# Attention operands of a four-layer transformer kernel: one transpose per tile with row copies by DMA, maxima of 8 heads placed by a DMA, and weighting grouped by 4 heads

## The chip, the cores and the metric

The kernel runs on the eight cores of one Trainium2 chip. All cores run the same program. Each core computes one tile of 128 output rows and keeps all its intermediate data on chip. The metric is the device time in microseconds (us) of the slowest core.

In the text PE is the matrix engine (TensorE), PEld its weight loads, DVE the vector engine, ACT the scalar engine, POOL the general engine (GpSimd) and SP the engine that issues all DMAs here. PSUM is the memory that PE writes its results to. It has eight banks of 512 float32 columns.

## The reference, cut to what matters

Two sequences of 512 tokens with 144 channels go through four transformer blocks. Each block modulates its input by a conditioning vector (shift, scale and gate, from one matrix product), then does attention with 16 heads of 9 channels, then an MLP with 576 hidden channels. The blocks differ in their norm, block 1 and block 3 also normalise each head of the queries and keys, and block 2 has four experts, of which the best two are mixed per token.

```python
h = _modulate(_ln(x), sh_msa, sc_msa)
qkv = (h @ w_qkv + b_qkv).reshape(B, N, 3, nh, hd).transpose(2, 0, 3, 1, 4)
q, k, v = (qkv[0], qkv[1], qkv[2])
attn = jax.nn.softmax(jnp.einsum('bhqd,bhkd->bhqk', q, k) * hd ** (-0.5), axis=-1)
o = jnp.einsum('bhqk,bhkd->bhqd', attn, v).transpose(0, 2, 1, 3).reshape(B, N, C)
x = x + g_msa[:, None, :] * (o @ w_proj + b_proj)
```

## The kernel before, in words

**Tiles and layers.** A core takes the whole sequence of its token in four tiles of 128 rows (t = 0 to 3), rolled so that its own tile is tile 0. Layers 0, 1 and 2 are computed for all four tiles. Layer 3 has queries for tile 0 alone, but needs the keys and values of all four.

**Steps.** The work is a list of named steps, each with parts on one or more engines. A planner (`dependencies`, `plan`) orders the steps of each engine once, from a table of lengths (`PARTS`) and offsets (`HEAD_START`). The engines then run these fixed orders and wait for each other by semaphores. What a step waits for therefore also holds everything that stands behind it in the order of its engine.

**From the projection to the operands.** For each tile, `qkv` and `qkv_tail` (L766, L768) project the normed input into one PSUM bank, `WIDE`. To keep float32 accuracy with bf16 operands, every query and key value is split into three bf16 parts (high, middle, rest). A dot product of 9 channels becomes one of 81 pairs of parts. The tensors `q_parts` and `k_parts` hold these 81 values for each head, each part written three times (padded to 96). ACT writes the first part (L868, L869, L876, L880), `split_k` on DVE (L1134 to L1136) and `split_q` on POOL (L1201 to L1203) write the others.

**Rows.** PE then turns these parts so that the 96 values lie on partitions: `rows_k` and `rows_q` (L781) do four heads at a time, by one matmul with the identity for each head. So each tile has four `rows_k` and four `rows_q` of 4 matmuls. DVE copies a `rows_k` from PSUM to `k_rows` (L1141), ACT a `rows_q` to `q_rows` (L884).

**Scores, maxima, exponentials.** `max` (L667) computes the scores of one head against all keys, and DVE reduces them to a maximum (L974). After four heads, `max_split` splits the maxima into two bf16 parts (L982, L983), `max_rows` turns them by four matmuls of 2 columns (L674), and ACT copies them into two more rows of `q_rows` (L802). These rows meet two rows of minus ones in `k_rows`, so the next score product comes out with the maximum already subtracted. `exp` (L687) computes these scores for four heads and one tile of keys, and ACT takes the exponential into one of `RING` = 6 buffers `probs` (L810). `pv` (L701) then weights the values with that one buffer: 4 heads side by side in the array, one 32-column strip each.

**Early and late keys.** For tile 0 of each layer the work is done in two parts, for key tiles 0 to 2 first (`max_early`) and for key tile 3 when it is there (`max_late`). The parts are scaled and added by DVE.

**After attention.** `out_copy`, `turn_out`, `oT` and `proj` give the projected output, then come the norm, `fc1`, `fc2` and `add` (per expert in layer 2). The result of the last tile is what the next layer's last keys wait for.

**Loads.** SP issues all loads in a written order. Layers 1 and 2 are loaded after POOL has cleared the `tail` tensors (L1207, after the last `split_q` of layer 0), the weights of layer 3 after layer 0 has used its own. The tensors `tail` and `ada_tail` hold the last 16 rows of each weight and its bias, 17 rows.

## Time and profile before

| | us |
|---|---|
| runs of the kernel | 522.44, 522.75, 523.68 (median 522.75) |
| span of the profiled execution, slowest core (core 0) | 523.7 |
| the profiled execution's own time | 523.7, the span: nothing lies around it |
| spans of the eight cores | 511.5 to 523.7 |
| PE busy | 449.9 (86% of the span) |
| DVE busy | 355.0 (68%) |
| ACT busy | 301.8 (58%) |
| POOL busy | 99.2 (19%) |

The profile is that of one execution, on its slowest core. A busy PE is one whose pipeline holds something; it isn't PE at its peak. The chain of work that ended last follows the last instruction back to what released it, step by step, so its shares say which engine and line the end waited for. A matmul in float32 stands in the trace as two instructions, so a weighting step of 4 matmuls is 8 instructions of line 701.

### The profile page before, as it was taken

How to read it: one execution, taken by the hardware profiler on the slowest of the kernel's cores; microseconds unless marked ns; L12 is line 12 of the kernel's file. 1: busy time of each engine (PE TensorE's matmuls, PEld its weight loads, DVE VectorE, ACT ScalarE, POOL GpSimd, SP SyncE). 2: the span in 40 equal slices, each digit the busy share in tenths (PEclk: the TensorE clock that was granted, in tenths of full speed). 3: DMA queues.
4: the chain of work that ended last, by engine and by line, in shares of the span. 5: the costliest groups of instructions: out<-in, count | busy, mean ns of one | idle time of the engine just before them, and what ended most of it. 6: DMA issues, size and time to landing. Idle time of an engine off the chain costs nothing.

```text
span 523.7 us, 12236 instructions; the slowest of 8 cores (511.5 to 523.7 us)
## 1 busy us (share of the span) xinstructions
PE 449.9 (86%) x4698; PEld 317.7 (61%) x4698; DVE 355.0 (68%) x934; ACT 301.8 (58%) x641; POOL 99.2 (19%) x106
## 2 busy tenths in 40 slices
PE   1476999999999889999998779999999998778845
PEld 1254666776787656666666546567677696664424
DVE  3468758768664678477786589886876767776621
ACT  1245657667663476366776558847675675535611
POOL 2266000004346241000022201000000422202000
PEclk9979879999885799589999899999999999998956
DMA  7000910000000200000000000000000000000000
GB/s 198 25 1 1 275 49 1 2 3 3 1 2 1 88 31 3 1 2 1 2 3 1 2 0 3 1 2 1 1 3 1 2 1 1 3 0 1 1 1 6
DMA packets 2511, 9.48 MB, mean 18 GB/s; under 512 B 524, under 2 KB 1164, under 8 KB 2307
## 3 DMA queue, kind: packets, MB, share of 16 engines
q1 hardware_dynamic: 2456, 8.71, 5.7%
q8 instruction: 39, 0.64, 0.5%
q14 instruction: 16, 0.13, 0.1%
HBM read 8.64 MB, written 0.07 MB: 17 GB/s over the span
## 4 chain that ended last, share of the span: by engine, by line
PE 71%; DVE 16%; ACT 6%; issue 4%; DMA 2%; POOL 1%; SPq 0%; DVEq 0%; ACTq 0%; POOLq 0%
PE ps L701 11%; PE ps L626 10%; PE ps L687 9%; PE ps L667 8%; PE ps L627 8%; PE ps L756 6%; PE ps L781 4%; PE ps L674 3%; DVE mx L974 3%; PE ps L766 3%; PE ps L768 3%; DMA tail<-in_tail 2%; PE ps L710 2%; PE ps L622 1%; DVE k_rows L1141 1%
## 5 line engine op out<-in xcount | busy, mean ns | idle before, releaser
L974 DVE TENSOR_REDUCE mx<-ps 128x1 f32<-128x512 f32 (+1 forms) x208 | 129.2, 643 | 39.8 <-PE ps L667 38.8
L810 ACT ACTIVATE probs<-ps 128x512 f32<-128x512 f32 x208 | 116.6, 593 | 33.1 <-PE ps L687 30.3
L667 PE MATMUL ps<-k_rows,q_rows 96*128 96x512 bf16 (+1 forms) x208 | 77.0, 393 | 12.8 <-DVE k_rows L1141 7.5
L701 PE MATMUL ps<-probs,v_unit 128*32 128x128 f32 x1664 | 82.0, 290 | 1.8 <-ACT probs L810 1.6
L687 PE MATMUL ps<-q_rows,k_rows 98*128 98x128 bf16 x832 | 79.0, 227 | 4.0 <-ACT q_rows L802 1.7
L687 PEld LDWEIGHTS ps<-q_rows,k_rows 98*128 98x128 bf16 x832 | 57.4, 101 | 29.1 <-issue 9.1
L1182 POOL TENSOR_TENSOR rstd<-var,half 128x1 f32<-128x1 f32 x29 | 16.2, 559 | 302.3 <-DVE var L1035 227.8
L1087 DVE SCALAR_TENSOR_TENSOR hid<-hid,hid_x 128x640 f32<-128x640 f32 x50 | 41.2, 826 | 29.5 <-ACT hid L850 23.0
L626 PE MATMUL ps<-hT,main 128*128 128x128 f32 (+1 forms) x250 | 55.5, 306 | 4.7 <-ACT hT_tail L830 4.3
L802 ACT ACTIVATE q_rows<-ps 2x512 bf16<-2x512 f32 x68 | 40.1, 589 | 29.0 <-PE ps L674 28.1
L1141 DVE TENSOR_SCALAR k_rows<-ps 96x512 bf16<-96x512 f32 x64 | 43.4, 682 | 19.1 <-PE ps L781 18.5
L701 PEld LDWEIGHTS ps<-probs,v_unit 128*32 128x32 f32 x1664 | 40.7, 111 | 23.1 <-issue 10.2
L627 PE MATMUL ps<-hT_tail,tail 128*128 128x128 f32 (+1 forms) x250 | 51.4, 289 | 0.0
L626 PEld LDWEIGHTS ps<-hT,main 128*128 128x128 f32 (+1 forms) x250 | 37.7, 193 | 14.5 <-ACT hT_tail L830 5.3
L1189 POOL TENSOR_TENSOR hrstd<-hvar,half 128x16 f32<-128x16 f32 x13 | 37.8, 2905 | 43.7 <-DVE hvar L1113 23.3
L756 PE MATMUL ps<-main,hid 128*128 128x144 f32 x250 | 39.0, 303 | 7.5 <-issue 4.5
L667 PEld LDWEIGHTS ps<-k_rows,q_rows 96*128 96x128 bf16 x208 | 20.2, 101 | 36.3 <-DVE mx L974 16.7
L884 ACT ACTIVATE q_rows<-ps 96x512 bf16<-96x512 f32 x52 | 29.9, 586 | 18.9 <-PE ps L781 18.4
L756 PEld LDWEIGHTS ps<-main,hid 128*128 128x128 f32 x250 | 33.9, 198 | 11.2 <-issue 6.4
L627 PEld LDWEIGHTS ps<-hT_tail,tail 128*128 128x128 f32 (+1 forms) x250 | 39.5, 195 | 0.0
L781 PE MATMUL ps<-identb,k_parts 128*96 128x128 bf16 x256 | 28.6, 241 | 7.9 <-DVE k_parts L1136 4.9
L828 ACT ACTIVATE hT<-ps,mod 128x128 f32<-128x128 f32 x29 | 13.4, 461 | 37.2 <-PE ps L623 21.6
(167 smaller groups left out, 642.5 us busy)
## 6 DMA issues: line engine op xcount, KB each, us to landing
main<-in_main SPq DMA_DIRECT2D x1, 2666.0 KB, 22.5
main<-in_main SPq DMA_DIRECT2D x3, 720.0 KB, 11.5
ada<-in_ada SPq DMA_DIRECT2D x4, 432.0 KB
main<-in_main SPq DMA_DIRECT2D x4, 216.0 KB
X<-in_x SPq DMA_DIRECT2D x1, 288.0 KB, 7.6
ada_tail<-in_ada_tail SPq DMA_DIRECT2D x4, 57.4 KB
tail<-in_tail SPq DMA_DIRECT2D x3, 76.5 KB
tail<-in_tail SPq DMA_DIRECT2D x1, 191.5 KB
```

The costliest lines, as they stand in the source:

```text
L626: pe.matmul(o, lhs, rhs, start=True, stop=False)
L627: return pe.matmul(o, lhs_tail, rhs_tail, start=False, stop=True)
L667: pe.matmul(bank[:, 0:width], q_rows[0:MROW, h, tile_cols(t)], keys[0:MROW, h, 0:width], start=True, stop=True).then_inc(max_psum, 1)
L687: last = pe.matmul(bank[:, i * P:(i + 1) * P], k_rows[l % 2][0:KROWS, g * G + i, tile_cols(kt)], q_rows[0:KROWS, g * G + i, tile_cols(t)], ...
L701: last = pe.matmul(ps[OC * i:OC * (i + 1), OUTB, g * P:(g + 1) * P], v_unit[l % 2][:, kt, g * G + i, :], probs[:, n % RING, i, :], start=( ...
L756: last = pe.matmul(ps[:, DVEB, 0:C], hid[:, hidden_buffer(l, t, e), c, :], w["w2"][:, e, c, :], start=(c == 0), stop=(c == FC - 1))
L781: last = pe.matmul(bank[0:MROW, i * P:(i + 1) * P], parts[:, g * G + i], identb[:], start=True, stop=True)
L802: act.activation(group_rows(q_rows, MROW, KROWS, t, g), ps[MROW:KROWS, ACTB].rearrange("p (h q) -> p h q", h=G), ACT.Copy).then_inc(act_re ...
L810: act.activation(flat(probs[:, n % RING]), ps[:, KEYB + bank % 2], ACT.Exp).then_inc(key_read, 1)
L974: dve.tensor_reduce(mx[:, t, part, step[3]:step[3] + 1], scores[:, 0:width], AX.X, ALU.max).then_inc(max_read, 1)
L1087: dve.scalar_tensor_tensor(out=m, in0=m, scalar=1.0, in1=flat(hid_x[:, b]), op0=ALU.add, op1=ALU.mult).then_inc(hid_inner if kind == "inne ...
L1141: dve.tensor_scalar(group_rows(k_rows[l % 2], 0, MROW, *step[2:]), ps[0:MROW, MAXB + n % 2].rearrange("p (h q) -> p h q", h=G), 1.0, None, ...
```

## The change: what it does

**Rows by one transpose and copies.** `split_k` and `split_q` now write each part once, into `parts` (27 values per head, four heads side by side: 108 columns). `rows_k` and `rows_q` become one step per tile with 4 PE transposes of 108 columns, for all 16 heads, into bf16 PSUM. DVE (keys) or ACT (queries) copies 108x512 values to `k_flat` or `q_flat`. SP then issues three DMAs that each write 27 of the 81 rows of `k_rows` or `q_rows`, which gives the threefold repetition. `max` waits for these DMAs (`q_placed`, `k_placed`).

**Maxima.** `max_split` and `max_rows` take 8 heads at a time. PE transposes one 128x128 tile, ACT copies 16x128 values to `mx_moving`, and SP issues a DMA that writes them into the two rows of `q_rows`. The first `exp` of these heads waits for it (`max_moved`).

**Weighting.** `pv` is one step for four heads and all key tiles (16 matmuls; `pv_early` 12 and `pv_late` 4 for tile 0). `RING` is 8.

**Smaller edits.** ACT no longer copies queries and keys of layers 0 and 2 to `qk`: DVE subtracts straight from PSUM, and the bank `WIDE` is held until it has. The 17-row loads become one of 16 rows and one of 1 row. SP loads `X` first, and the loads of layers 1 and 2 no longer wait for `split_q`. The load of layer 3 is a step in SP's order. The last layer projects no queries for tiles 1 to 3. The chunk of `fc1` with 64 columns is computed with 128.

```diff
-MROW = -(-PAIRS // 32) * 32
+MROW = PAIRS
...
-RING = 6
+RING = 8
+PACK = 4
+FLAT = SPLIT * HD * PACK
...
-        q_rows = sb("q_rows", [P, H, L], BF16)
+        q_rows = sb("q_rows", [P, NT, H, P], BF16)
...
+        q_flat, k_flat = (sb(n, [FLAT, 2, H * P // PACK], BF16) for n in ("q_flat", "k_flat"))
...
-        mx_parts = sb("mx_parts", [P, NT, 2, H, 2], BF16)
+        mx_parts = sb("mx_parts", [P, 2, NH2, P], BF16)
+        mx_moving = sb("mx_moving", [2 * HALF, 2, NH2, P], BF16)
...
+        def flat_rows(rows, t):
+            return rows[0:MROW, t].rearrange("r (a g) q -> r a (g q)", a=PACK)
...
-                sp.dma_start(W[l]["tail"][0:ONE + 1], a[f"tail{l}"]).then_inc(qkv_in[l], 16)
+                columns = slice(0, W[l]["loaded"])
+                sp.dma_start(W[l]["tail"][0:TAIL, columns], a[f"tail{l}"][0:TAIL]).then_inc(qkv_in[l], 16)
+                sp.dma_start(W[l]["tail"][ONE:ONE + 1, columns], a[f"tail{l}"][ONE:ONE + 1]).then_inc(qkv_in[l], 16)
...
+            for step in order["SP"]:
+                kind, l = step[0:2]
+                if kind == "rows_q":
+                    t = step[2]
+                    sp.wait_ge(key_read, use(KEY_BANKS, *step) + 1)
+                    for j in range(SPLIT):
+                        sp.dma_start(flat_rows(q_rows, t)[j::SPLIT], q_flat[:, no(*step) % 2]).then_inc(q_placed[t], 16)
+                if kind == "rows_k":
+                    t = step[2]
+                    sp.wait_ge(max_read, use(MAX_BANKS, *step) + 1)
+                    for i in range(SPLIT):
+                        sp.dma_start(flat_rows(k_rows[l % 2], t)[i * SPLIT * HD:(i + 1) * SPLIT * HD],
+                                     k_flat[:, no(*step) % 2]).then_inc(k_placed[t], 16)
+                if kind == "max_rows":
...
+                    sp.dma_start(q_rows[MROW:KROWS, t, hh * HALF:(hh + 1) * HALF],
+                                 mx_moving[:, part, hh]).then_inc(max_moved[part][hh], 16)
+                if kind == "load":
...
-                    for i in range(G):
-                        last = pe.matmul(ps[MROW:KROWS, ACTB, i * P:(i + 1) * P], mx_parts[:, t, part, g * G + i, :], identb[:],
-                                         start=True, stop=True)
-                    last.then_inc(max_rows, 1)
+                    pe.transpose(ps16[:, ACTB, 0:P], mx_parts[:, part, hh], identb[:]).then_inc(max_rows, 1)
...
-                        pe.wait_ge(act_read, use(ACT_BANK, "max_rows", l, t, part, g) + 1)
+                        hh = g * G // HALF
+                        pe.wait_ge(max_moved[part][hh], moved(l, t, part, hh))
...
-                    for i in range(G):
-                        last = pe.matmul(ps[OC * i:OC * (i + 1), OUTB, g * P:(g + 1) * P],
-                                         v_unit[l % 2][:, kt, g * G + i, :], probs[:, n % RING, i, :],
-                                         start=(kt == kts[0]), stop=(kt == kts[-1]))
+                    for kt in kts:
+                        slot = no("exp", l, t, g, kt) % RING
+                        pe.wait_ge(key_read, use(KEY_BANKS, "exp", l, t, g, kt) + 1)
+                        for i in range(G):
+                            last = pe.matmul(ps[OC * i:OC * (i + 1), OUTB, g * P:(g + 1) * P],
+                                             v_unit[l % 2][:, kt, g * G + i, :], probs[:, slot, i, :],
+                                             start=(kt == kts[0]), stop=(kt == kts[-1]))
...
+                if kind == "rows_k":
+                    pe.wait_ge(k_split, no("split_k", *step[1:]) + 1)
+                    turned_bank(MAX_BANKS, MAXB, max_read, *step)
+                    for g in range(H // PACK):
+                        last = pe.transpose(ps16[0:FLAT, MAXB + use(MAX_BANKS, *step) % 2, g * P:(g + 1) * P],
+                                            projected(*step[1:])[1][:, 1, g], identb[:])
+                    last.then_inc(max_psum, 1)
...
+                    dve.tensor_copy(k_flat[:, n % 2], ps16[0:FLAT, MAXB + bank % 2, 0:H * P // PACK]).then_inc(max_read, 1)
```

The program order of PE at the opening, before: from the projection of tile 1 in layer 0 on (L766, L768), with the identity matmuls of tile 0's keys and queries (L781).

```order
L766 MATMUL ps<-main,hT 128x432
L781 MATMUL ps<-identb,k_parts 96x128 x4
L768 MATMUL ps<-tail,hT_tail 128x432
L622 MATMUL ps<-ident,xn 128x128
L623 MATMUL ps<-ident,xn 16x128
L781 MATMUL ps<-identb,k_parts 96x128 x4
L781 MATMUL ps<-identb,q_parts 96x128 x4
L781 MATMUL ps<-identb,k_parts 96x128 x4
L781 MATMUL ps<-identb,q_parts 96x128 x4
L781 MATMUL ps<-identb,k_parts 96x128 x4
L781 MATMUL ps<-identb,q_parts 96x128 x4
L781 MATMUL ps<-identb,k_parts 96x128 x4
```

The same place now (L841, L844 are the projection, L857 the keys, L850 the queries).

```order
L841 MATMUL ps<-main,hT 128x432
L857 MATMUL ps<-identb,parts 108x128 x4
L844 MATMUL ps<-tail,hT_tail 128x432
L697 MATMUL ps<-ident,xn 128x128
L698 MATMUL ps<-ident,xn 16x128
L850 MATMUL ps<-identb,parts 108x128 x4
L841 MATMUL ps<-main,hT 128x432
```

Before, the keys and queries of tile 0 took 32 identity matmuls, of which 24 stand in these rows. Now they take 8 transposes.

PE again, in the attention of layer 0, before: maxima scores (L667), exponent scores (L687), weighting (L701) and the turning of maxima (L674).

```order
L667 MATMUL ps<-k_rows,q_rows 128x512
L701 MATMUL ps<-probs,v_unit 32x128 x4
L667 MATMUL ps<-k_rows,q_rows 128x512
L687 MATMUL ps<-q_rows,k_rows 128x128 x8
L667 MATMUL ps<-k_rows,q_rows 128x512
L701 MATMUL ps<-probs,v_unit 32x128 x4
L667 MATMUL ps<-k_rows,q_rows 128x512
L687 MATMUL ps<-q_rows,k_rows 128x128 x4
L674 MATMUL ps<-identb,mx_parts 2x128 x4
L687 MATMUL ps<-q_rows,k_rows 128x128 x4
L701 MATMUL ps<-probs,v_unit 32x128 x4
```

A stretch of the same layer now: L744 is the maxima scores, L762 the exponent scores, L777 the weighting, L750 the transpose of maxima.

```order
L750 MATMUL ps<-identb,mx_parts 128x128
L762 MATMUL ps<-q_rows,k_rows 128x128 x8
L777 MATMUL ps<-probs,v_unit 32x128 x16
L697 MATMUL ps<-ident,o_tile 128x128
L698 MATMUL ps<-ident,o_tile 16x128
L744 MATMUL ps<-k_rows,q_rows 128x512 x2
L762 MATMUL ps<-q_rows,k_rows 128x128 x8
L701 MATMUL ps<-main,oT 128x144
L702 MATMUL ps<-tail,oT_tail 128x144
L744 MATMUL ps<-k_rows,q_rows 128x512 x2
L762 MATMUL ps<-q_rows,k_rows 128x128 x8
L777 MATMUL ps<-probs,v_unit 32x128 x16
```

The weighting now stands in runs of 16 where it stood in runs of 4. Over the whole program its 832 matmuls stood in 143 unbroken runs, and now stand in 60.

SP's order where layer 0 passes into layer 1, now (before there were only the loads): L651 copies key rows, L646 query rows, L658 maxima; the lines between are the load of layer 3.

```order
L651 DMA k_rows<-k_flat 27x4x512 x3
L611 DMA ada<-in_ada 128x864
L612 DMA ada_tail<-in_ada_tail 16x864
L613 DMA ada_tail<-in_ada_tail 1x864
L616 DMA main<-in_main 128x432
L618 DMA tail<-in_tail 16x1152
L619 DMA tail<-in_tail 1x1152
L622 DMA main<-in_main 128x1440
L646 DMA q_rows<-q_flat 27x4x512 x3
L658 DMA q_rows<-mx_moving 2x8x128
L651 DMA k_rows<-k_flat 27x4x512 x3
```

The load stands between the key rows of tile 2 and the query rows of tile 2 and first maxima of layer 1, so these queue behind it.

## Rows read from the trace of the kernel before

**Rows 1.** Windows of core 0 by stage: busy us and (instructions) per engine, clock.

```profile
50.00:147.00 97.00, 95.71 (x1129) 66.80 (x1127) 70.10 (x186) 66.23 (x135) 15.37 (x13) 0.91 0.15 45
...
147.00:184.00 37.00, 33.31 (x231) 26.23 (x229) 20.43 (x64) 16.75 (x38) 17.51 (x13) 0.68 0.12 38
...
184.00:285.00 101.00, 96.36 (x1113) 64.12 (x1111) 72.39 (x184) 66.64 (x138) 13.94 (x14) 0.90 0.01 4
...
315.00:434.00 119.00, 114.88 (x1308) 83.44 (x1305) 91.42 (x238) 83.07 (x177) 13.40 (x13) 1.00 0.01 2
```

**Rows 2.** The chain that ended last: the page's shares, then three attention stretches.

```profile
PE 71%; DVE 16%; ACT 6%; issue 4%; DMA 2%; POOL 1%; SPq 0%; DVEq 0%; ACTq 0%; POOLq 0%
...
by line: PE ps L701 18.5%; PE ps L667 16.1%; PE ps L687 15.9%; PE ps L626 10.6%; PE ps L627 9.4%; PE ps L674 5.7%; PE ps L756 4.7%; PE ps L781 3.9%; PE ps L710 2.0%; DVE mx L974 1.9%; PE ps L766 1.9%; PE ps L622 1.7%; PE ps L768 1.6%; issue
...
by line: PE ps L667 16.5%; PE ps L701 16.1%; PE ps L687 14.7%; PE ps L626 8.6%; PE ps L627 7.4%; PE ps L674 5.3%; DVE mx L974 4.1%; PE ps L781 3.3%; PE ps L756 2.8%; PE ps L710 2.1%; issue 1.8%; PE ps L766 1.8%; DVE k_parts L1136 1.3%; DVE 
...
by line: PE ps L626 13.9%; PE ps L701 13.4%; PE ps L687 12.3%; PE ps L756 11.2%; PE ps L627 10.5%; PE ps L667 7.5%; PE ps L674 3.7%; DVE mx L974 3.6%; issue 3.0%; PE ps L781 2.2%; ACT probs L810 1.5%; PE ps L622 1.4%; DVE hid L1087 1.4%; PE
```

**Rows 3.** The same chain, 147 to 184 us, then 477 to 500 us.

```profile
by line: PE ps L627 16.8%; PE ps L626 16.5%; PE ps L781 9.5%; PE ps L766 7.1%; PE ps L768 6.4%; PE ps L756 5.6%; DVE k_rows L1141 5.1%; DVE hid L1087 4.2%; PE ps L701 3.7%; DVE mx L974 3.2%; issue 2.5%; PE ps L622 1.7%; PE ps L710 1.6%; ACT
by line: PE ps L687 18.0%; PE ps L701 16.1%; ACT q_rows L802 15.6%; issue 10.2%; ACT probs L810 9.8%; DVE mx L974 6.8%; PE ps L674 5.1%; PE ps L667 5.0%; PE ps L781 4.4%; PE ps L661 3.4%; PE ps L710 2.8%; ACT attn_t L817 2.6%; ACT k_parts L
```

**Rows 4.** Groups of TensorE by line: count, busy us, mean ns, idle before.

```profile
L781 PE MATMUL ps<-identb,k_parts 128*96 128x128 bf16 x256 | 28.6, 241 | 7.9 <-DVE k_parts L1136 4.9 <-DVE k_rows L1141 2.3 <-DVE mx L974 0.6
...
L781 PE MATMUL ps<-identb,q_parts 128*96 128x128 bf16 x208 | 23.5, 245 | 0.6 <-ACT q_rows L884 0.6
...
L674 PE MATMUL ps<-identb,mx_parts 128*2 128x128 bf16 x272 | 27.5, 226 | 3.7 <-DVE mx_parts L983 1.9 <-ACT hT_tail L830 1.5
```

**Rows 5.** TensorE in order of time, 129.7 to 131.8 us: start, length, line.

```profile
129.70 0.40 PE L687 MATMUL ps<-q_rows,k_rows 98*128 98x128 bf16 x4
130.03 0.42 PE L701 MATMUL ps<-probs,v_unit 128*32 128x128 f32 x8
130.38 0.42 PE L781 MATMUL ps<-identb,q_parts 128*96 128x128 bf16 x4
130.74 1.08 PE L701 MATMUL ps<-probs,v_unit 128*32 128x128 f32 x32
131.75 0.38 PE L626 MATMUL ps<-sT,ada 128*128 128x1 f32 x2
```

**Rows 6.** Groups of VectorE and ScalarE on rows and maxima.

```profile
L1141 DVE TENSOR_SCALAR k_rows<-ps 96x512 bf16<-96x512 f32 x64 | 43.4, 682 | 19.1 <-PE ps L781 18.5
...
L1136 DVE TENSOR_TENSOR k_parts<-rest,k_parts 128x432 bf16<-128x432 f32 x16 | 13.5, 842 | 0.5
...
L802 ACT ACTIVATE q_rows<-ps 2x512 bf16<-2x512 f32 x68 | 40.1, 589 | 29.0 <-PE ps L674 28.1
...
L974 DVE TENSOR_REDUCE mx<-ps 128x1 f32<-128x384 f32 x64 | 34.0, 550 | 10.6 <-PE ps L667 10.3
```

**Rows 7.** The chain at the opening: start us, length us, what.

```profile
3.35 11.06 DMA tail<-in_tail
...
19.20 1.78 PE ps L766 x2
...
50.35 0.61 PE ps L687 x4
```

**Rows 8.** All engines in order of time at the opening, two rows.

```profile
2.02 0.35 SPq L576 DMA_DIRECT2D X<-in_x  x1
...
9.69 0.31 DVE L1032 BATCH_NORM_STATS2 st<-X 128x6 f32<-128x144 f32 x1 [4.33 <-DMA X<-in_x]
```

**Rows 9.** DMA issues: KB each, median us from issue to landing.

```profile
X<-in_x SPq DMA_DIRECT2D x1, 288.0 KB, 7.6
...
out<-X SPq DMA_DIRECT2D x1, 72.0 KB, 1.6
```

**Rows 10.** Span and granted clock of the slowest core.

```profile
core 0: 523.7 us, clock 0.906
```

483 lines of the change are left out of this document (254 added, 229 removed).

## The prediction

> **What bounds the kernel now.** I read the windows by stage first, because the mean share of PE hides stages with different limits. Three stretches of attention, 50 to 147, 184 to 285 and 315 to 434 us, make up 97 + 101 + 119 = 317 us of the 523.7. In them PE is busy for 95.7 + 96.4 + 114.9 = 307 us, which is 97% [rows 1]. DVE is busy for 234 us of the 317 (74%) and ACT for 216 us (68%). So PE is the bound there, with room on the other two. The second view is the chain that ended last. PE holds 71% of it, DVE 16%, ACT 6% [rows 2]. Shares of that chain, not busy time, say what an edit is worth, so I take each stretch's own shares.
>
> The stretches between two layers are different. From 147 to 184 us PE holds 33.3 of 37 us, but at a mean granted clock of 0.68 [rows 1], and the chain changes between PE and DVE [rows 3]. The opening is a third kind: the first projection starts at 19.20 us, behind a transfer of the 17-row `tail` that took 11.06 us, and the first exponent scores start at 50.35 us [rows 7].
>
> **Attention.** Three things leave PE.
>
> First, the turning of rows. 464 identity matmuls took 28.6 + 23.5 = 52.1 us, 0.112 us each [rows 4]. Now there are 29 steps (16 for keys, 13 for queries) of 4 transposes, 116 in all. A transpose of 108 columns into bf16 PSUM stands in no row. It also moves 128 columns, so I take 0.112 us. The bounds are half of that and, at the slower of the two PE clocks, twice. In the three stretches the chain holds 3.9%, 3.3% and 2.2% of L781 [rows 2], which is 3.8 + 3.3 + 2.6 = 9.7 us. A quarter stays, so 7.3 us go.
>
> Second, the turning of maxima. 272 matmuls of line 674 took 27.5 us [rows 4], and the chain holds 5.7%, 5.3% and 3.7% of them [rows 2], which is 5.5 + 5.4 + 4.4 = 15.3 us. Now there are 34 transposes, an eighth, so 13.4 us go.
>
> Third, breaks around weighting. A lone step started 0.33 us after the exponent scores ahead of it (129.70 to 130.03), and the next step started 0.35 us later. In a run of four steps one takes (131.75 - 130.74) / 4 = 0.25 us [rows 5]. So a run costs about 0.08 us to enter and 0.10 us to leave. The order now has 60 runs for 143, and 83 x 0.18 = 15 us. Of the 52 groups 48 lie in layers 0 to 2, so I put 14 us here.
>
> The sum is 34.7 us. DVE and ACT are relieved too: 64 key copies of 682 ns become 16, and 68 maxima copies of 589 ns become 34 [rows 6], so neither becomes the bound of the whole. But at a shorter stretch their share rises (if 14 of its 234 us go, DVE is busy for 220 of 282 us, 78%), and each wait of a two-bank ring then shows on PE. I count 85%: **30 us less**.
>
> **The opening.** DVE reached X at 9.69 us, after 4.33 us of waiting [rows 8]. `tail` holds up everything else, from 3.35 to 14.41 us, and the projection came 4.8 us after it. Loading X first and 16 rows apart from the seventeenth should bring `tail` in with the main weights, at about 9 us. So the first projection comes near 13.8 us, 5.4 us sooner. Then four key copies per tile become one (3 x 0.68 = 2.0 us of DVE) and the three-fold splits shrink (0.84 to about 0.3 us [rows 6]). Over the three tiles that is about 8 us less. New in this place: three issues of 0.35 us [rows 8] and one landing for the rows, four more maxima (4 x 0.55 us [rows 6]) ahead of the first exponential, and a landing for the maxima, together about 7 us. By then the rows of tile 3 are also done, which before ran between the first exponentials, and I credit 3 us for them. Sum: **9 us less**. The bounds are 5 and 12.
>
> **Landings.** A copy between on-chip tensors stands in no row. The shortest landing shown is 1.6 us for the 72 KB output; X with 288 KB took 7.6 us behind another load [rows 9]. I take 2 us for 110 KB or less with nothing ahead, since the queue is nearly idle after the opening (4 and 2 GB/s in the attention of layers 1 and 2 [rows 1]); 1.6 and 7.6 us stay as the bounds.
>
> The Trainium skill says in "DMA: Bandwidth & Descriptors", section "Why a DMA increments its semaphore by 16 and not by 1", that a transfer uses as many of 16 engines as divide the slowest dimension on both sides. The 11.06 us of the 17-row `tail` agrees, since 17 leaves one engine. By this rule the row copies (27 rows from 108) run on nine and the maxima (2 rows) on two. By estimate that adds some 0.6 us to each set of rows, and 3 us in all where five sets are exposed; the sum above stays with 2 us.
>
> **Between layers.** From 147 to 184 us the chain holds 9.5% of L781 and 5.1% of the key copies L1141, 3.5 + 1.9 us [rows 3]; three quarters of both go, 4 us. What comes: the last keys are all placed by one set, 3 x 0.35 + 2 = 3 us after the copy, and the first exponentials wait for a maxima transfer of about 2.3 us where ACT's copy took 0.59 us. After layer 0 the load of layer 3 also stands ahead of the first maxima on SP. I see no gain or loss left: **0 us** for each of the three passages, between -3 and +3.
>
> **Layer 3.** From 477 to 500 us the chain holds 15.6% of the maxima copies L802, 5.1% of L674, and 4.4% of L781 [rows 3], together 5.8 us, of which some 5 us go. Against it stand one set of keys (3 us) and two maxima transfers with little to do behind them (2 us): **0 us**. The end, after 500 us, is not touched.
>
> **Sum.** 523.7 - 30 - 9 = 484.7 us. The profiled execution lies 0.95 us above the median of the runs, so I predict **484 us**.
>
> **Rivals.**
>
> *The landings cost more than they free (slower).* Each first `exp` of a half waits for `max_moved`, and PE runs in order: behind it wait maxima scores, weighting and all of the next tile. If a landing takes 4.6 us, halfway between the two rows, it exceeds the cover of four maxima (4 x 0.55 us [rows 6], 2.2 us) by some 2.3 us. That 17 times in 34, and 10 more times for rows, is 27 x 2.3 = 62 us, so the time is 546 us. It decides from 39 / 27 = 1.4 us of uncovered landing per place on. For it: `tail` shows how long a narrow transfer can take. Against it: that one stood in a crowded queue, and in the attention rows now planned other scores stand between transpose and use. The same section of "DMA: Bandwidth & Descriptors" in the Trainium skill speaks for it, since by it two engines carry every maxima transfer and also a share of the rows.
>
> *PE's gain stops at another engine.* If DVE's chain of reductions follows PE closely, only half of the 35 us shows, 17 us. Then 523.7 - 17 - 9 = 498 us. For it: DVE holds 16% of the chain. Against it: DVE idles for 83 of 317 us.
>
> *The clock falls.* The mean granted clock is 0.906 [rows 10], and it fell to 0.68 in a stretch where PE still held 90% of the time [rows 1]. PE's busy time would be about 449.9 - 39 - 24 - 15 = 372 us. At 0.86 this takes 372 x (0.906 / 0.86 - 1) = 20 us more: 504 us. "TensorE: Matmul & The Clock Gate", Part 1, in the Trainium skill says that activity releases the throttle, so a lighter PE would speak for this rival; which way the level moves no row here shows.
>
> *Everything lands.* All 35 us in attention, 3 us in each passage between layers and 12 us at the opening: 523.7 - 35 - 9 - 12 = 468 us.
>
> *Nothing moves.* The PE work that goes is real and in the chain, so a time of 522.75 us needs an exact balance of gain and landings.
>
> **Chances.** Forecast (474 to 492) 0.45; everything lands (under 474) 0.20; gain stops at another engine 0.15; clock 0.08; landings 0.09; no change 0.03. The range 458 to 510 holds the first four but for their edges, 0.82. A measurement of this kernel can tell 0.3% (1.6 us) from no change. Faster by more: 0.45 + 0.20 + 0.15 + 0.08 = 0.88; within: 0.03; slower: 0.09.
>
> **What the profile will show.** Right: the transposes at most 0.15 us each; a weighting run of 16 matmuls about 1.0 us long; the first projection by 15 us; PE above 90% in attention; landings of maxima and rows near 2 us. Wrong: PE waiting for a DMA ahead of L762 or L744 for over 1 us at most places; the weighting as dear in runs as alone; the rows of layer 0 held behind the early loads until after 35 us; a granted clock under 0.86.

## The result, and the profile after the change

The changed kernel takes 543.4 us (median of 4 runs, 538.4 to 547.2), the kernel before 522.6 us. The ratio is 1.036, with a 95% interval of 1.031 to 1.041. One of the four runs (547.2 us) is over 1.5% above the fastest and is left out of the ratio. So it is 3.6% slower, where the prediction said 484 us and put only 9% on slower. The profiled execution took 541.7 us; its slowest core spans 539.9 us.

The first view is span and granted clock of each core. The slowest and the fastest core of the profiled execution:

```profile
core 0: 539.9 us, clock 0.799
...
core 7: 521.9 us, clock 0.832
```

The row of before to set beside it is [rows 10], 523.7 us at 0.906. Over the eight cores the mean clock is 0.82, against 0.92 before. The page then gives the busy time of the engines, and slice by slice PE's busy tenths and the clock's:

```profile
PE 429.9 (80%) x4112; PEld 315.2 (58%) x4112; DVE 309.5 (57%) x823; ACT 237.6 (44%) x547; POOL 86.8 (16%) x102
...
PE   2648999999774899898886689989998976886345
...
PEclk9975579799976658699998766679999996868555
...
PE 63%; DVE 16%; DMA 7%; ACT 5%; issue 4%; SPq 3%; POOL 2%; DVEq 0%; ACTq 0%; POOLq 0%
```

PE has 586 matmuls less and 20 us less of busy time, but over long stretches it runs at the lower of its two levels (1.2 GHz, a 5 in the last row but one). Waits for DMAs and their issue, which held 2% of the chain [rows 2], now hold 10% of it, 7% and 3%.

The groups that answer to [rows 4] and [rows 6], with the counts and the mean lengths in ns:

```profile
L857 PE MATMUL ps<-identb,parts 128*108 128x128 bf16 x64 | 8.3, 266 | 17.3 <-DVE parts L1216 17.3
L750 PE MATMUL ps<-identb,mx_parts 128*128 128x128 bf16 x34 | 9.1, 267 | 1.6 <-DVE mx_parts L1056 1.4
L777 PE MATMUL ps<-probs,v_unit 128*32 128x128 f32 x1664 | 68.6, 310 | 1.0 <-ACT probs L887 1.0
L744 PE MATMUL ps<-k_rows,q_rows 81*128 81x512 bf16 (+1 forms) x208 | 86.5, 447 | 24.7 <-DMA k_rows<-k_flat 13.5 <-DVE mx L1044 9.5
L737 PE MATMUL ps<-k_rows,q_rows 81*128 81x128 bf16 x64 | 8.2, 287 | 6.6 <-DMA k_rows<-k_flat 5.5 <-DVE mx L1040 1.1
...
L1224 DVE COPY k_flat<-ps 108x512 bf16<-108x512 bf16 x16 | 6.7, 421 | 7.9 <-PE ps L857 6.4 <-DMA k_rows<-k_flat 1.2
...
L878 ACT ACTIVATE mx_moving<-ps 16x128 bf16<-16x128 bf16 x34 | 8.9, 261 | 32.9 <-PE ps L750 32.8
```

The removed work is gone: 64 transposes in 8.3 us stand for the 256 key matmuls of 28.6 us, and the 1664 instructions of the weighting took 68.6 us, where they took 82.0 before, in spite of the lower clock. The 34 transposes of maxima hold PE for 9.1 us, though, where the prediction's eighth of 27.5 us is 3.4. Key copies on DVE fell from 43.4 us to 6.7 and maxima copies on ACT from 40.1 to 8.9. But PE now waits 17.3 us ahead of the transposes of keys (7.9 before, [rows 4]) and 19.0 us (13.5 + 5.5) for key rows to land.

A run of 16 weighting matmuls beside its neighbour in order of time, to set beside [rows 5]:

```profile
129.69 1.08 PE L777 MATMUL ps<-probs,v_unit 128*32 128x128 f32 x32
130.70 0.51 PE L701 MATMUL ps<-main,oT 128*128 128x144 f32 x2
```

The next instruction starts 1.01 us later, as the four steps in a row did before (131.75 - 130.74).

To see where the time went I cut both traces at the same events: at each layer's first exponent scores and at its last weighting. The windows of the changed kernel between them (length, busy us and instructions of each engine, clock):

```profile
0.00:50.00 50.00, 24.85 (x87) 12.49 (x87) 24.56 (x74) 11.27 (x27) 18.05 (x36) 0.83 0.67 189
50.00:141.60 91.60, 90.47 (x1069) 68.40 (x1068) 57.92 (x157) 51.62 (x118) 10.92 (x12) 0.83 0.04 10
141.60:184.60 43.00, 26.60 (x119) 17.10 (x116) 21.78 (x58) 11.10 (x27) 19.89 (x16) 0.75 0.26 75
...
280.80:312.60 31.80, 20.95 (x95) 13.14 (x96) 17.53 (x49) 9.82 (x25) 4.34 (x7) 0.79 0.19 53
312.60:426.10 113.50, 104.55 (x1177) 81.46 (x1175) 77.57 (x205) 63.93 (x147) 10.45 (x10) 0.85 0.03 8
426.10:481.50 55.40, 42.90 (x265) 34.58 (x266) 34.29 (x85) 20.74 (x50) 9.33 (x7) 0.83 0.09 25
481.50:515.70 34.20, 20.59 (x237) 14.49 (x235) 11.87 (x36) 11.55 (x26) 3.45 (x2) 0.65 0.04 12
```

The kernel before, from one layer's last weighting to the next layer's first exponent scores (three passages), and layer 3:

```profile
148.80:183.90 35.10, 31.41 (x181) 24.88 (x182) 18.95 (x57) 15.56 (x36) 15.71 (x13) 0.66 0.13 39
...
287.70:314.60 26.90, 19.74 (x152) 14.31 (x151) 18.09 (x48) 14.57 (x33) 4.47 (x7) 0.94 0.00 1
...
438.40:476.60 38.20, 29.11 (x212) 22.45 (x213) 26.20 (x75) 17.12 (x43) 5.70 (x5) 0.96 0.00 1
476.60:499.40 22.80, 18.73 (x266) 10.98 (x264) 16.12 (x45) 14.56 (x28) 2.91 (x1) 0.95 0.01 2
```

The same stretches in four kernels, each on the slowest core of its profile (us, the clock in brackets; the last two columns are runs told below):

| stretch | before | changed | with 128 rows | combined |
|---|---|---|---|---|
| opening, to the first exponential | 50.4 (.93) | 50.0 (.83) | 48.7 (.75) | 53.5 (.79) |
| attention, layers 0 to 2 | 98.4 + 103.8 + 123.8 = 326.0 | 91.6 + 96.1 + 113.5 = 301.2 | 81.4 + 92.5 + 104.5 = 278.4 | 86.3 + 80.7 + 102.4 = 269.4 |
| its clock | .91 .90 1.0 | .83 .83 .85 | .96 .91 .97 | .89 1.0 .98 |
| three passages | 35.2 + 26.8 + 38.2 = 100.2 | 43.0 + 31.9 + 55.4 = 130.3 | 42.8 + 33.6 + 55.2 = 131.6 | 33.5 + 31.8 + 53.3 = 118.6 |
| their clock | .66 .94 .96 | .75 .79 .83 | .72 .70 .87 | .85 .84 .90 |
| layer 3 | 22.8 (.95) | 34.3 (.65) | 34.5 (.65) | 22.9 (.78) |
| end | 24.3 | 24.2 | 24.2 | 23.3 |

So the opening gained nothing, attention gained 25 us, the passages lost 30 us and layer 3 lost 11.5 us: 16 us more in the profiled span.

### The profile page after: what moved, and what is told of

It reads as the page before. It is cut to its first block, busy times and chain, and to the rows that moved or that the text cites. A ratio compares the mean times of both kernels' runs of the same rounds, so it can differ in the third digit from the quotient of the medians.

```text
span 539.9 us, 10754 instructions; the slowest of 8 cores (521.9 to 539.9 us)
## 1 busy us (share of the span) xinstructions
PE 429.9 (80%) x4112; PEld 315.2 (58%) x4112; DVE 309.5 (57%) x823; ACT 237.6 (44%) x547; POOL 86.8 (16%) x102
## 4 chain that ended last, share of the span: by engine, by line
PE 63%; DVE 16%; DMA 7%; ACT 5%; issue 4%; SPq 3%; POOL 2%; DVEq 0%; ACTq 0%; POOLq 0%
PE ps L762 10%; PE ps L777 10%; PE ps L744 9%; PE ps L701 8%; PE ps L702 8%; PE ps L831 6%; DVE mx L1044 5%; DMA k_rows<-k_flat 4%; PE ps L841 3%; DVE hid L1159 2%; PE ps L844 2%; ACT probs L887 2%; PE ps L697 1%; SPq L651 1%; DMA q_rows<-mx_moving 1%
## 5 line engine op out<-in xcount | busy, mean ns | idle before, releaser
L744 PE MATMUL ps<-k_rows,q_rows 81*128 81x512 bf16 (+1 forms) x208 | 86.5, 447 | 24.7 <-DMA k_rows<-k_flat 13.5
L762 PE MATMUL ps<-q_rows,k_rows 83*128 83x128 bf16 x832 | 87.3, 248 | 8.0 <-ACT probs L887 3.7
L762 PEld LDWEIGHTS ps<-q_rows,k_rows 83*128 83x128 bf16 x832 | 66.7, 112 | 35.1 <-issue 14.9
L777 PE MATMUL ps<-probs,v_unit 128*32 128x128 f32 x1664 | 68.6, 310 | 1.0 <-ACT probs L887 1.0
L701 PE MATMUL ps<-hT,main 128*128 128x128 f32 x250 | 53.9, 300 | 5.8 <-ACT hT_tail L907 3.7
L777 PEld LDWEIGHTS ps<-probs,v_unit 128*32 128x32 f32 x1664 | 48.1, 122 | 16.4 <-issue 9.6
L702 PE MATMUL ps<-hT_tail,tail 128*128 128x128 f32 x250 | 52.2, 293 | 0.0
L744 PEld LDWEIGHTS ps<-k_rows,q_rows 81*128 81x128 bf16 x208 | 21.9, 109 | 51.6 <-DVE mx L1044 30.0
L701 PEld LDWEIGHTS ps<-hT,main 128*128 128x128 f32 x250 | 42.6, 211 | 10.0 <-ACT hT_tail L907 5.5
L702 PEld LDWEIGHTS ps<-hT_tail,tail 128*128 128x128 f32 x250 | 41.8, 210 | 0.0
L905 ACT ACTIVATE hT<-ps,mod 128x128 f32<-128x128 f32 x29 | 13.1, 452 | 41.7 <-PE ps L698 31.9
L926 ACT ACTIVATE hid_x<-ps 128x512 f32<-128x512 f32 x25 | 14.9, 596 | 32.7 <-PE ps L702 32.7
L841 PE MATMUL ps<-main,hT 128*128 128x432 f32 (+1 forms) x32 | 20.7, 740 | 6.3 <-DVE rest L1212 3.5
L932 ACT ACTIVATE hid<-hid 128x640 f32<-128x640 f32 x25 | 18.4, 736 | 16.1 <-DVE hid L1159 16.1
```

The lines of the kernel that those rows point to most:

```text
L701: pe.matmul(o, lhs, rhs, start=True, stop=False)
L702: return pe.matmul(o, lhs_tail, rhs_tail, start=False, stop=True)
L744: pe.matmul(bank[:, 0:tiles * P], q_rows[0:MROW, t, h], keys[0:MROW, 0:tiles, h], start=True, stop=True).then_inc(max_psum, 1)
L762: last = pe.matmul(bank[:, i * P:(i + 1) * P], k_rows[l % 2][0:KROWS, kt, g * G + i], q_rows[0:KROWS, t, g * G + i], start=True, stop=True)
L777: last = pe.matmul(ps[OC * i:OC * (i + 1), OUTB, g * P:(g + 1) * P], v_unit[l % 2][:, kt, g * G + i, :], probs[:, slot, i, :], start=(kt = ...
L841: pe.matmul(ps[:, WIDE, columns_of(*step[1:])], hT[:, 0], w["qkv"][:, columns_of(*step[1:])], start=True, stop=False)
```

## The experiments

Theories of the clock and of the waits were set against each other. A: PE's new waits lower the clock. B: a lighter PE is granted less clock, wherever it waits (B1: by how much of the array works; B2: by its matmuls or its busy time). C: the clock is no matter, landings and order do it all. Of C two halves were later run apart, D: the engines' orders were planned from lengths that don't hold, and E: the transfers' landings stand bare. All ratios are to the kernel before on the same chip; the changed kernel's is 1.036.

**Thinned matmuls in the kernel before.** One matmul where four were, the result copied four times; nothing else. So the turning of three heads in four is left out, and all heads of a group get the data of the first.

```diff
-                    for i in range(G):
-                        last = pe.matmul(bank[0:MROW, i * P:(i + 1) * P], parts[:, g * G + i], identb[:],
+                    last = pe.matmul(bank[0:MROW, 0:P], parts[:, g * G], identb[:], start=True, stop=True)
```

> The kernel before with the matmuls thinned that the change removes, and no other change: each turning of rows is one identity matmul instead of four (348 fewer), each turning of maxima one instead of four (204 fewer); the copies read that one result four times, so all heads of a group get the data of the first. Orders, waits and transfers stay. Theory A (the clock fell because PE waits more): nothing new waits here, so the clock stays near 0.91 and the matmuls' share of the chain goes, 552 x 0.112 us x about 0.4 on the path = some 25 us: about 498 us. Theory B (a lighter PE is granted a lower clock): the clock of all cores falls below 0.87 and the time stays within 8 us of 522.6. Theory C (landings and order alone, the clock is no matter): like A, about 498 us.

Measured: ratio 1.007 (1.003 to 1.012), so not faster but slightly slower, with 552 matmuls less. The mean clock of the cores is 0.87 (0.92 before). The slowest core, and the attention of layer 0 on it:

```profile
core 5: 523.8 us, clock 0.863
...
50.70:151.40 100.70, 99.04 (x1080) 67.09 (x1080) 71.64 (x190) 67.55 (x136) 16.70 (x12) 0.84 0.15 43
```

In that stretch PE is as busy as before (98%), the orders and waits are those of before, and the clock is 0.84 (0.91). Averaged over the eight cores the effect is smaller: the stretch takes 94.9 us at 0.90, before 97.7 us at 0.93. This is in the main what B said (three of the eight cores stay above its 0.87), and A and C fall as the whole cause: taking work off PE pays nothing here where the clock goes with it. The values on which PE works differ in this run too, and no run separates that from the count.

**128 rows of the array.** In the changed kernel the score products feed 126 and 128 rows in place of 81 and 83. The added rows are zero. The only new work is three clearings of 3.5 us each on DVE and POOL; the minus ones are loaded behind them, not among the first loads.

```diff
-MROW = PAIRS
-KROWS = MROW + 2
+MROW = P - 2
+KROWS = P
...
+                        dve.memset(upper(k_rows[0]), 0.0).then_inc(keys_cleared, 1)
```

> The changed kernel with the score products spread over all 128 rows of the array: maxima and minus ones lie in rows 126 and 127, rows 81 to 125 are zero in both operands, so a maxima score feeds 126 rows (81 in the changed kernel) and an exponent score 128 (83). Count, length and order of instructions, waits and transfers stay. Theory B1 (the granted clock follows how much of the array works, rows by columns): the mean clock of the cores rises to 0.90 or more and the time falls to between 480 and 515 us. Theory B2 (it follows the number and length of matmuls, or PE's busy time): clock 0.81 to 0.83, 536 to 545 us. Theory A (the waits do it): as B2.

Measured: ratio 0.996 (0.992 to 0.999), 520.2 us: 3.9% below the changed kernel, for the same instructions. The mean clock is 0.87 (0.82). The time lies just outside the range that B1 gave, the clock below what it gave; the direction and the order of size are B1's, not B2's. Two windows of the changed kernel, then the same two of this one:

```profile
50.00:60.00 10.00, 9.97 (x77) 7.55 (x77) 4.43 (x11) 4.19 (x9) 0.00 (x0) 0.50 0.13 35
60.00:70.00 10.00, 10.00 (x72) 7.31 (x71) 4.95 (x15) 3.11 (x8) 0.00 (x0) 0.50 0.01 2
```

```profile
50.00:60.00 10.00, 9.91 (x125) 7.59 (x124) 6.67 (x22) 5.28 (x13) 0.00 (x0) 0.92 0.09 25
60.00:70.00 10.00, 9.68 (x141) 6.20 (x139) 8.85 (x17) 6.06 (x13) 0.00 (x0) 1.00 0.01 3
```

PE is busy all the time in both. In the changed kernel it stays at the lower level for these 20 us and does 149 instructions; with more rows of the array at work it is at the higher level and does 266. Attention falls from 301 to 278 us on the slowest cores (from 294.7 to 277.8 averaged over eight), passages and layer 3 don't (table above). So the clock accounts for this part of the attention. On the passages the run says nothing: the clock did not rise there (0.72, 0.70 and 0.87, against 0.75, 0.79 and 0.83).

**128 rows in the kernel before** (exponent scores over 128 rows for 98).

> The kernel before with exponent scores over 128 rows of the array (98 before; rows 98 to 127 zero), all else as before. Theory B1: the clock rises from 0.92 by up to 0.04 and the time falls to between 505 and 518 us. Theories A and B2: same time within 2 us.

Measured: ratio 0.988 (0.981 to 0.996), 518.1 us, mean clock 0.935. As B1 said, a smaller effect where there was less clock to win; the time is that of before within 2%.

**Matmuls into PE's waits.**

```diff
+            def fill(o, n):
+                for _ in range(n):
+                    pe.matmul(o, identb[:], identb[:], start=True, stop=True)
```

> The changed kernel with identity matmuls (128 columns, bf16, result overwritten) added on PE just ahead of nine waits, as many as would fill each wait at 0.11 us apiece: 165 ahead of four first score products of a layer, 134 ahead of five transposes of keys. Nothing else is changed. Theory A (PE's waits lower the clock): the clock behind them stays at the high level, mean clock 0.86 or more, and some 215 us of PE work that ran at a mean of 0.62 run faster: 505 to 525 us. Theory B (too little work everywhere): 299 matmuls are half of the 586 that went, so the clock rises a little, 535 to 545 us. Theory C: no gain, 543 to 550 us.

Measured: ratio 1.017 (1.011 to 1.023), mean clock 0.84: 1.8% below the changed kernel with 299 matmuls more. The run on its own chip took 535.5 us, at the edge of B's range and far from A's. Needless work pays for itself, but waits alone are not what holds the clock down. More matmuls and a higher clock would fit B2 as well as B1.

**Loads of layers 1 and 2 held back.**

```diff
-            load_qkv(1)
-            load_rest(1)
-            load_qkv(2)
-            load_rest(2)
+            later = {("max_rows", 0, 1, 1, 1): 1, ("max_rows", 0, 3, 1, 1): 2}
```

> The changed kernel with the loads of layers 1 and 2 (projection, tail, rest) moved on SP from the start to behind the maxima transfers of tiles 1 and 3 of layer 0. The row copies of the opening then have only the loads of layer 0 ahead of them. All theories: the first keys land about 3 us after their last issue (10.5 us in the changed kernel), so the wait of 6.3 us ahead of the first maxima scores shrinks, though 21 issues of 0.78 us still stand in a row on SP. Theory A (waits lower the clock): the low clock from 40 to 80 us goes too, together 15 to 20 us: about 525 us. Theory B: the wait alone, 5 us: 538 us, clock still under 0.83. Theory C: 536 us.

Measured: ratio 1.025 (1.018 to 1.031), clock 0.83. Against the changed kernel that is 1.1% or 5.8 us, with intervals that touch; the profiled spans differ by 2.8 us. First the chain of the opening in the changed kernel (start, length), then in this one:

```profile
22.96 0.80 SPq L651
...
23.80 10.47 DMA k_rows<-k_flat
...
36.88 4.28 DMA k_rows<-k_flat
```

```profile
34.80 0.78 SPq L648
35.63 0.78 SPq L648
36.45 2.98 DMA k_rows<-k_flat
```

The key rows of tile 0 landed 10.5 us after the issue, behind the loads of layer 2; now it is 3.0 us. But the first exponential comes only 1.7 us sooner (48.3 us), since by then the chain runs through other work: presets on POOL ahead of the queries' split, and issues of 0.78 us in a row on SP.

**Weighting undone, in the changed kernel.** One step for each key tile, six buffers.

```diff
-                put(pv, *[last(("exp", l, t, g, kt)) for kt in kts], following("pv", (pv, "PE")))
+                    put(("pv", *s), last(("exp", *s)), following("pv", (("pv", *s), "PE")))
```

> The changed kernel with the weighting undone: one step for each key tile again, ring of 6 buffers, as before the change. If runs of 16 save the 14 us that the prediction counted, this is slower than the changed kernel by as much: about 555 us. If the grouped weighting holds the exponentials and the tile's output back by more than it saves (out of tile 2 of layer 2 left 3.7 us later, and then the experts of tile 3), this is faster: 530 us. Theory A: the clock rises if the shorter steps fill PE's waits, above 0.84; Theory B: it stays at 0.81.

Measured: ratio 1.145 (1.138 to 1.152), 603 us, clock 0.75. This is 57 us above the changed kernel, four times the 14 us of the prediction's term. Neither forecast of the time holds, and the clock fell below theory B's 0.81.

**Weighting grouped, in the kernel before.** The same edit the other way round.

> The kernel before with the weighting changed alone: four heads over all key tiles in one run of 16 (12 early, 4 late), ring of 8 buffers. The prediction's term says 14 us less: 509 us at an unchanged clock. From the undoing of the same part in the changed kernel, which cost 57 us against it, more: 480 to 500 us and a clock above 0.93. If the grouped step delays the exponentials and a tile's output: 525 to 535 us.

Measured: ratio 1.051 (1.045 to 1.058), 550 us, clock 0.89: 27 us slower alone, above all three forecasts. The two runs have opposite signs, so neither is the price of the part. Each step has another length now, the planner wrote other orders for all engines, and its offsets had been chosen for other steps. That led to theory D.

**Maxima undone, in the changed kernel.** Four heads, matmuls of 2 columns, ACT copies them into rows 96 and 97.

> The changed kernel with the maxima undone: four heads at a time, four matmuls of 2 columns and a copy by ACT into rows 96 and 97 as before the change, no transfer. Row copies, weighting and loads stay as changed. If the transfers of maxima cost what they free, the time is that of the changed kernel, 538 to 545 us. If their landings (1.8 us each, some on the chain) cost more than the 13 us counted for the matmuls: 530 us. If the prediction's 13 us are real: 553 us. Theory B1: 2-column matmuls give the array little work, the exponent scores feed 98 rows instead of 83, so the clock rises a little, to 0.83 or 0.84.

Measured: ratio 1.138 (1.129 to 1.146), 596 us, clock 0.79. About 20 us of it stand in the opening (first exponential at 70.1 us), where the first key rows landed 19.4 us after their issue, presumably behind the zero rows, which were loaded as 17 rows; the rest has the same flaw as the two runs before it. Inconclusive on the part itself, except in layer 3: 26.2 us in place of 34.3.

**New orders.** The changed kernel with its table of lengths set to those of the trace; no instruction is added or removed.

```diff
-    "rows_q": (("PE", 0.4), ("ACT", 0.55), ("SP", 0.3)), "rows_k": (("PE", 0.4), ("DVE", 0.4), ("SP", 0.3)),
+    "rows_q": (("PE", 0.27), ("ACT", 0.55), ("SP", 2.4),),
+    "rows_k": (("PE", 0.27), ("DVE", 0.4), ("SP", 2.4),),
...
-"pv": (("PE", 0.8),), "pv_early": (("PE", 0.65),), "pv_late": (("PE", 0.35),),
+"pv": (("PE", 1.01),), "pv_early": (("PE", 0.79),), "pv_late": (("PE", 0.24),),
```

> The changed kernel with its planner's table of lengths set to what the traces show, and nothing else: 2.4 us of SP for three row copies (0.3 in the table), 0.65 for a maxima copy (0.1), 1.01 and 0.79 us for a weighting of 16 and 12 matmuls (0.8, 0.65), 1.72 for a set of modulations (1.1), 0.83 for a gate (0.55), the first projection at 13.8 us (8). Only the written orders of the engines change. Theory D (the orders were planned from wrong lengths, and a good part of the longer passages and of layer 3 is that): walking through both orders with the measured lengths at full clock, the new one is 17 us shorter, so 520 to 530 us. Theory E (the passages are long because of the landings themselves): 537 to 545 us. Theory B says nothing of the order; the clock stays at 0.81 to 0.83.

Measured: ratio 1.014 (1.006 to 1.022), 2.1% or 11 us below the changed kernel at the same clock (0.82). D holds for part of the loss. In the profiled spans attention is 10 us shorter, the passages and layer 3 together 9.5 us, and the opening 4 us longer. PE's wait for key rows at L744 in the changed kernel, 13.5 us, is 3.5 us here:

```profile
L768 PE MATMUL ps<-k_rows,q_rows 81*128 81x512 bf16 (+1 forms) x208 | 82.8, 436 | 15.3 <-DVE mx L1068 10.1 <-DMA k_rows<-k_flat 3.5
```

**The two undone parts, with new orders.** Both are compared with the run that has only the new orders (1.014).

> The run with the weighting undone (one step for each key tile, ring of 6), now with its orders planned from the measured lengths too. It is to be compared with the run that has only the new orders. If the grouped weighting is worth its 57 us by itself: 580 us or more. Theory D (most of the 57 us was an order planned for something else): within 15 us of the run with the new orders alone; the breaks between weighting and scores then cost at most the 14 us that the prediction counted.

Measured: ratio 1.069 (1.063 to 1.075), so 5.5% or 29 us slower than with the weighting grouped, mean clock 0.77 against 0.82. Half of the 57 us was the order, but 29 us is still twice the prediction's term. The weighting's own group, first here and then with it grouped:

```profile
L792 PE MATMUL ps<-probs,v_unit 128*32 128x128 f32 x1664 | 93.0, 330 | 0.6 <-ACT probs L900 0.4
```

```profile
L801 PE MATMUL ps<-probs,v_unit 128*32 128x128 f32 x1664 | 70.7, 315 | 0.0
```

The weighting's own busy time is 22 us longer. But most of what shows in attention goes with the clock: there PE is busy for 302 us at 0.70, 0.85 and 0.82 (by layer), and for 275 us at 0.80, 0.87 and 0.93 with the weighting grouped. Busy time multiplied by the clock, an estimate of PE's work at full clock, is 238 us in both. Attention is 18 us longer, the passages and layer 3 are 16 us longer in the profile. So the run shows what the grouping is worth, but not that the breaks between weighting and scores cost PE anything at a fixed clock.

> The run with the maxima undone (four heads, matmuls of 2 columns, copy by ACT), now with orders planned from the measured lengths, and with its zero rows loaded as 16 rows and 1 row, so that they don't hold up the first row copies. To be compared with the run that has only the new orders. The prediction's 13 us for 238 matmuls less, at an unchanged clock: 13 us slower than that run. If the landings of maxima take the gain back: equal. Layer 3, from first exponential to last weighting, falls from 34 us to 26 or less, since nothing hides its maxima transfers.

Measured: ratio 1.029 (1.023 to 1.036), so 1.5% or 8 us slower than with the transfers. Attention is 302.5 us (291.0 with the transfers) and the last passage and layer 3 together 76.6 us (87.1). So the transfers of maxima win 11.5 us in attention and lose 10.5 us there. A later opening (61.9 us against 54.1) and the first two passages (5.4 us longer) make up the rest of the profiled spans' difference of 14.6 us. The prediction's 13 us are near what attention shows, though the clock was higher with the maxima undone (0.82, 0.89, 0.97 against 0.80, 0.87, 0.93), and not right in the sum. Layer 3 alone is 28.5 us, over the 26 expected; in the run beside it the border between passage and layer 3 fell elsewhere, so I compare their sum.

**Row copies doubled.** Four sets of keys are copied twice.

```diff
+DOUBLED = [("rows_k", 1, 2), ("rows_k", 2, 2), ("rows_k", 3, 2), ("rows_k", 3, 3)]
...
+                    if step in DOUBLED:
+                        for i in range(SPLIT):
+                            sp.dma_start(spare_rows(DOUBLED.index(step), i), k_flat[:, no(*step) % 2]).then_inc(k_placed[t], 16)
```

> The changed kernel with four sets of key rows copied twice: tile 2 of layers 1, 2 and 3 and tile 3 of layer 3 (the sets that the first score products of a layer wait for), each first into rows that nobody reads, and the scores wait for both. Each set is so 2.4 us of SP longer (three issues of 0.78 us), and its landing perhaps 3 us. If row copies stand bare in the passages: 4 x 2.4 to 4 x 5 us, 553 to 563 us. If other work covers them: 541 to 546 us.

Measured: ratio 1.036 (1.031 to 1.040), the same as the changed kernel. PE's waits for key rows grew:

```profile
L754 PE MATMUL ps<-k_rows,q_rows 81*128 81x512 bf16 (+1 forms) x208 | 85.3, 442 | 26.5 <-DMA k_rows<-k_flat 15.5 <-DVE mx L1054 9.4
L747 PE MATMUL ps<-k_rows,q_rows 81*128 81x128 bf16 x64 | 9.0, 309 | 8.8 <-DMA k_rows<-k_flat 8.1 <-DVE mx L1050 0.7
```

They are 23.6 us where they were 19.0, and the first two passages and layer 3 are 3.1, 1.4 and 2.5 us longer in the profile, against 9.6 us of added issue; the third passage is 3.0 us shorter. Averaged over the eight cores they are 2.2, 2.2 and 2.4 us longer and the third passage 1.5 us shorter. So in three of the four stretches the added 2.4 us of issue stand almost bare, as E says, and the whole shows none of it within 0.5%, with another clock in attention (0.78 to 0.90 by layer). E is a part of the cause and not the main one; how much the copies cost at a fixed clock stays open.

**Maxima transfers doubled.**

> The changed kernel with every maxima transfer made twice (first to rows that nobody reads; the exponent scores wait for both): 34 more issues of 0.65 us on SP. The rival 'landings cost more than they free' has them bare at 17 to 27 places: 11 to 18 us, 554 to 561 us. If most are covered, as PE's wait of 3.6 us for maxima in all says: up to 4 us, 543 to 547 us.

Measured: ratio 1.044 (1.038 to 1.050), 0.8% or some 4 us more for 22 us of added issue, and the intervals overlap, so the 4 us are not clear of noise. Most landings are covered, as expected of the second case.

**Combined.** 128 rows, held loads, new orders, and planner offsets chosen anew for the measured lengths.

> The changed kernel with three things together: score products over 128 rows of the array (as in the run with 128 rows), the loads of layers 1 and 2 held (as in the run on loads), and the orders planned from the measured lengths, with the planner's offsets chosen anew for these lengths. If the gains add: 4.0% and 1.1% against the changed kernel from those two runs, and theory D's 17 to 25 us, so 490 to 500 us, faster than the kernel before by 4 to 6%. Theory E: 512 to 516 us.

Measured: ratio 0.938 (0.934 to 0.942), 489.3 us, faster than both kernels. The slowest core, and the attention of layer 1 on it:

```profile
core 7: 487.7 us, clock 0.896
...
173.30:254.00 80.70, 75.07 (x1040) 55.14 (x1039) 59.73 (x152) 53.94 (x120) 10.86 (x15) 1.00 0.06 16
```

That attention took 103.8 us before and 96.1 in the changed kernel. By the ratios the gain against the changed kernel is 51 us; the three runs apart gave 21, 6 and 11. The other 13 us come from the new offsets or from the three together, which no run separates.

**Presets later, in the combined kernel.**

```diff
-                    if step == ("var", 0, NT - 1, 0):
+                    if step == ("split_q", 0, NT - 2):
                         preset()
```

> The combined kernel (128 rows, loads held, new orders) with GpSimd's presets moved from ahead of the first split of queries to behind the third. They take 5.9 us there, and the chain of the opening runs through them. If they hold the opening: the first exponential 4 to 6 us sooner and the whole 3 to 6 us less, 483 to 486 us. If the row copies or the order hold it anyway: same within 1.5 us.

Measured: ratio 0.933 (0.928 to 0.937), 487.4 us. The first exponential stands at 53.5 us as before the edit, so the presets did not hold it there. A gain of 0.5% is within both intervals. This is the fastest kernel of the study by its median.

## Why the prediction was wrong

**Where the sum failed.** By the profiled spans the prediction expected 39 us less and 16 us more came. Of the 55 us between, 41.6 lie in the two terms put at 0 us (the three passages and layer 3), 8.6 in the opening and 5 in attention. These two zero terms are the step that failed first. The second is that the whole sum kept the clock of before.

**Between layers, and layer 3: the steps that turned the sign.** The prediction said "I see no gain or loss left: 0 us for each of the three passages" and 0 us for layer 3. They are 30.1 and 11.5 us longer. PE's idle time in these four stretches grew from 24 to 53 us (passages 16.4, 10.8, 12.5 and layer 3 13.6 us, against 3.7, 7.2, 9.1 and 4.1). The other 12 us are busy time, 111 us for 99, and go with the clock: multiplied by the clock of each stretch both are about 85 us. That these stretches follow the clock shows within one execution of the kernel before, where the first passage took 35.2 us on core 0 at 0.66 and 29.4 us on core 3 at 0.94.

Three things lie in the idle time, by the trace. The keys of the last tile: before, the first scores of four heads could follow one copy of 0.68 us; now all 16 heads wait for three issues and one landing. In the passage after layer 0 this reads so in the chain:

```profile
168.46 0.77 SPq L651
...
169.28 0.77 SPq L651
...
170.09 2.96 DMA k_rows<-k_flat
```

That is 4.6 us from the first issue; the prediction counted 3 x 0.35 + 2 = 3 us, taking the issue from a load's row. In the four stretches PE waits 12.3 us for key rows to land, where before it waited 7.1 us for key copies. Second, and larger, PE stands in front of transposes of keys whose split is late: 15.9 us in these stretches, 0.7 before. The first passage, then the third with layer 3:

```profile
L857 PE MATMUL ps<-identb,parts 128*108 128x128 bf16 x8 | 1.1, 276 | 7.6 <-DVE parts L1216 7.6
...
L857 PE MATMUL ps<-identb,parts 128*108 128x128 bf16 x16 | 1.9, 251 | 7.5 <-DVE parts L1216 7.5
```

Third, work moved: from the last weighting of layer 2 to that of layer 3 stand 80 instructions of fc2 on PE, where before there were 40. The experts of tile 2 now run behind the attention of tile 3, not inside it. So some of the 10 us that layer 2's attention lost was handed on. New orders took 11 us of the whole back (shown), 9.5 of it in these stretches by the profile. With new offsets, held loads and 128 rows as well they are 141.5 us instead of 164.6, so some 23 of the 41.6 us are not bound to the change's own instructions. How the three share the idle time is read from traces only. The smaller edits (the bank `WIDE` held until DVE has subtracted, the load of layer 3 between the row copies) were not run alone, so their part is open.

**Attention, 30 us less.** Measured 25 us, which is near by luck, since two errors offset each other. At the clock that 128 rows brought (0.96, 0.91 and 0.97 by layer, against 0.91, 0.90 and 1.0 before) the stretch is 278 us, 48 us less: the work removed, with what moved behind the attention, was worth more than the 34.7 us counted. Of the terms, undoing the grouped weighting (14 us) costs 29 us in all, which goes with the clock and the passages and was not shown to be the breaks that the prediction counted; maxima (13.4 us) are 11.5 us in attention, at unequal clocks; rows (7.3 us) were not run alone. The lower clock then took 23 of the 48 us on the slowest cores, 17 averaged over eight.

**The clock: the rival that came, with a size two and a half times too small.** It had 0.08 and a level of 0.86. The mean clock of the slowest core is 0.80. PE's 429.9 us at 0.799 are 343 us at full clock; at the level of before (0.906) they would be 379 us, so by this estimate the fall costs 51 us of PE's time where the prediction had 20. The prediction's sum for PE, 372 us at 0.906, was right within 2%. So PE's work was sized well, and the step that failed here is that the sum kept the clock of before. The Trainium skill says in "TensorE: Matmul & The Clock Gate", Part 1, that activity releases the throttle. The runs agree: the clock went from 0.92 to 0.87 with thinned matmuls and from 0.82 to 0.87 with more rows fed. The prediction cited it and still said that no row shows which way the level moves; the reading of [rows 1], where PE was busy 90% of a passage at 0.68, should have told that a busy PE may still be throttled. That row is the slowest core's alone; on the other seven the clock in this passage was 0.78 to 0.94.

**The opening, 9 us less.** The first projection came at 13.85 us, as predicted (13.8), and the `tail`, now 16 rows, landed in 4.88 us where 17 rows took 11.06 [rows 7]. But the first exponential came at 50.0 us. The row copies landed behind loads that no longer waited for `split_q` (10.5 and 4.3 us), which the prediction named among what would show it wrong and did not price. With these loads held the opening is still 48.3 us; what holds it then is not shown by a run, since moving the presets, in the combined kernel, changed nothing.

**Landings.** Set apart from their issue they were sized well: 1.8 to 1.9 us for maxima and 2.7 to 3.0 us for rows with nothing ahead. The Trainium skill's rule that the prediction cited ("DMA: Bandwidth & Descriptors", section "Why a DMA increments its semaphore by 16 and not by 1", nine engines for 27 rows) gave an estimate of 0.6 us on top of the 2, so 2.6 us, a little under the 2.7 to 3.0 measured. That bears on it weakly, since the 2 us was itself a choice between 1.6 and 7.6, and no run varied the number of rows of a copy. The rival "landings cost more than they free" forecast 546 us, near the measured time, and was not the cause: doubling the maxima transfers cost 4 us, which is within noise, and doubling four row sets some 2 us in each of three stretches and nothing in the whole.

## What to carry to other kernels

Before counting a saving on PE, look at the granted clock beside PE's busy share: where PE is busy and throttled, taking matmuls away can leave the time as it was, as it did here, and feeding more rows of the array with the same instructions can shorten it. Where a planner writes the orders, put the new steps' measured lengths into its table before judging an edit, since the same edit, tried under old lengths in the two kernels, showed either sign. A copy that serves all heads at once also makes the first head wait for the last, so price it in the stretches where nothing else is ready.

## What the runs showed of the hardware

A transfer between on-chip tensors of 27 rows by 4 KB held SP for 0.76 to 0.83 us (one for 0.97) and a maxima transfer of 4 KB for 0.61 to 0.70 us, where a load took 0.25 to 0.45 us in most rows. 552 matmuls less gave no time back, and zero rows, which add nothing to the result, gave 3.9%. A busy PE was held at the lower of its levels for over 30 us in a row while it waited for next to nothing (31.5 us busy of 32.7):

```profile
41.30:74.00 32.70, 31.52 (x206) 19.54 (x207) 19.13 (x44) 9.61 (x22) 0.00 (x0) 0.50 0.09 24
```
